# Weight casts of both kinds mixed over slots 5 to 57 of the projections

## What was changed

A table `CAST_AT` gives the cast that each slot issues. There are 48 casts for slots 5 to 57: cast number j goes to slot 5 + 9j // 8. Of each five casts the first and the third are output weights and the other three fp8 weights, until the 16 output weights are through (cast 37, slot 46); the last casts are all fp8. At most one is issued in a slot, and some slots have none. The order within each kind, the semaphores and the rest of the queue stay the same.

```diff
+CAST_AT = {}
+for _j in range(48):
+    _two = _j % 5 in (0, 2) and _j < 40
+    CAST_AT[5 + _j * 9 // 8] = (("wo", sum(1 for i in range(_j) if i % 5 in (0, 2))) if _two
+                                else ("w8", sum(1 for i in range(_j) if i >= 40 or i % 5 not in (0, 2))))
...
-                if 12 <= n < 28:
-                    g.dma_start(whole(wo16_h, n - 12, 128 * SLAB), whole(wout_h, n - 12, 128 * SLAB)).then_inc(q_co, 16)
-                elif 28 <= n < 60:
-                    cast8(n - 28, 0)
+                if n in CAST_AT:
+                    what, i = CAST_AT[n]
+                    if what == "wo":
+                        g.dma_start(whole(wo16_h, i, 128 * SLAB), whole(wout_h, i, 128 * SLAB)).then_inc(q_co, 16)
+                    else:
+                        cast8(i, 0)
```

## The program it belongs to

```python
def _L0_attn_ref(hidden_states, in_proj_w, gate_proj_w, out_proj_w, ...):
    proj = hidden_states @ in_proj_w.T            # 2048 -> 4096
    gate = sigmoid(hidden_states @ gate_proj_w.T) # 2048 -> 4096
    ...
    # 4-tap causal convolution of proj, silu: X; dt = softplus(X . dt_w + dt_b)
    # scan along the sequence: s = exp(dt * A) * s + dt * Bp * X
    y = Cp * states + Dp * X
    return (y.reshape(B, L, INNER) * gate) @ out_proj_w.T

def _quantized_matmul(x, w, scale):
    wq = w.astype(float8_e4m3fn).astype(x.dtype)
    return einsum('bsi,io->bso', x, wq) * scale

def _L0_ffn_ref(x, ...):                          # 2048 -> 6144 -> 2048
    gate = silu(_quantized_matmul(x, gate_w, gate_scale))
    up = _quantized_matmul(x, up_w, up_scale)
    return _quantized_matmul(gate * up, down_w, down_scale)

x = x + layernorm(attn(layernorm(x)))
x = x + layernorm(ffn(layernorm(x)))
```

## Where the time went without the edit

| | before |
|---|---|
| device time, median of 3 runs | 3440.18 us (3429.67 to 3970.84) |
| span of the profiled execution, slowest core (5) | 3438.1 us |
| spans of the other cores in it, 0 to 4, 6, 7 | 3424.9, 3427.4, 3424.4, 3427.2, 3422.8, 3420.1, 3417.9 us |
| TensorE busy in the windows 300 to 520 and 520 to 620 us, core 0 | 220.00 and 100.00 us |
| the same, core 1 | 220.00 and 100.00 us |
| the same, core 3 | 206.91 and 100.00 us |
| the same, core 5 | 220.00 and 86.07 us |
| mean granted TensorE clock, core 5 | 0.974 |
| TensorE busy | 3220.8 us (94%) |
| VectorE busy | 2555.2 us (74%) |
| ScalarE busy | 1082.8 us (31%) |
| GpSimd's DMA queue (software), share of 16 engines | 40.9%, 282.31 MB |
| cast `wo16s<-wout`, issue to landing, median | 16.3 us |
| cast `w8s<-wf` in the projections, issue to landing, median | 11.7 us |

### Profiler output for the unedited kernel

How to read it: one execution, slowest core, us unless ns; L and a number is a source line. 1 busy time by engine, 2 the same in 40 slices (tenths; PEclk the granted TensorE clock), 3 DMA queues, 4 the chain that set the end, 5 groups by cost and what they waited for, 6 DMA issues and landing times.

```text
span 3438.1 us, 47369 instructions; the slowest of 8 cores (3417.9 to 3438.1 us)
## 1 busy us (share of the span) xinstructions
PE 3220.8 (94%) x14580; PEld 1428.5 (42%) x14580; DVE 2555.2 (74%) x3508; ACT 1082.8 (31%) x1203; POOL 362.0 (11%) x514
## 2 busy tenths in 40 slices
PE   5789998999997997888999999999999999999996
PEld 1334443444443443333444444444444444444442
DVE  5777767777776676666777897777688877767775
ACT  3556665666663122212112210111321111101124
POOL 1410000000000120110010001100200000020010
PEclk7889999999999999999999999999999999999998
DMA  8336997878756689776788898653733552372253
GB/s 210 73 59 105 135 143 100 115 98 116 99 107 240 220 262 263 243 228 150 129 163 251 179 185 227 202 117 123 263 135 134 185 190 86 111 257 86 86 192 139
DMA packets 165314, 550.67 MB, mean 160 GB/s; under 512 B 16256, under 2 KB 59312, under 8 KB 128976
## 3 DMA queue, kind: packets, MB, share of 16 engines
q0 software_dynamic: 43680, 282.31, 40.9%
q1 hardware_dynamic: 121392, 265.33, 23.4%
HBM read 512.97 MB, written 179.31 MB: 201 GB/s over the span
## 4 chain that ended last, share of the span: by engine, by line
PE 70%; DVE 10%; DMA 9%; issue 5%; ACT 3%; SPq 1%; POOL 1%; another core or an unknown queue 1%; DVEq 0%; ACTq 0%; POOLq 0%
PE pp L762 49%; PE pp L677 18%; DMA cxs<-eo 4%; DMA XA<-eoL 2%; DMA atb<-ats 2%; DVE cbuf L1118 1%; DVE u L1105 1%; DMA parts<-pbuf 1%; DMA xs<-x 1%; PE pp L770 1%; POOL o L443 1%; DVE drv L1139 1%; PE pp L704 1%; DVE sb L1370 1%; DVE tb L1322 1%
## 5 line engine op out<-in xcount | busy, mean ns | idle before, releaser
L677 PE MATMUL pp<-ln,slab 128*128 128x512 bf16 x4032 | 891.1, 382 | 25.5 <-DVE tails L1121 25.3
L677 PEld LDWEIGHTS pp<-ln,slab 128*128 128x128 bf16 x4032 | 396.5, 98 | 509.7 <-issue 40.7
L762 PE MATMUL pp<-XA,W 128*128 128x512 bf16 x1792 | 431.9, 385 | 38.7 <-DVE tb L1322 33.2
L762 PE MATMUL pp<-XA,wr 128*128 128x512 bf16 x1792 | 429.1, 383 | 20.7 <-DMA XA<-eoL 7.8
L1011 ACT ACTIVATE tb<-pp 128x512 f32<-128x512 f32 x176 | 104.7, 595 | 917.0 <-PE pp L762 916.0
L1118 DVE SCALAR_TENSOR_TENSOR cbuf<-pp,chanv_s,cbuf 128x1021 f32<-128x1021 f32 (+2 forms) x192 | 245.9, 1281 | 129.1 <-ACT cbuf L958 115.0
L762 PEld LDWEIGHTS pp<-XA,W 128*128 128x128 bf16 x1792 | 173.5, 99 | 266.1 <-issue 71.6
L762 PEld LDWEIGHTS pp<-XA,wr 128*128 128x128 bf16 x1792 | 176.2, 99 | 238.9 <-issue 33.4
L762 PE MATMUL pp<-XB,W 128*128 128x512 bf16 x1024 | 248.9, 387 | 23.8 <-DVE tb L1322 23.3
L762 PE MATMUL pp<-XB,wr 128*128 128x512 bf16 x1024 | 245.8, 382 | 14.6 <-DVE XB L1394 10.4
L417 POOL DMA_DIRECT2D wr<-w8s x144 | 78.2, 543 | 1348.2 <-PE pp L762 1295.4
(11 more groups left out here) (156 smaller groups left out, 4006.4 us busy)
## 6 DMA issues: line engine op xcount, KB each, us to landing
wr<-w8s POOLq DMA_DIRECT2D x144, 1024.0 KB, 5.3
parts<-pbuf SPq DMA_DIRECT2D x48, 1024.0 KB, 7.6
rbuf<-parts SPq DMA_DIRECT2D x96, 512.0 KB, 5.6
w8s<-wf POOLq DMA_DIRECT2D x72, 512.0 KB, 11.5
wr<-wo16s POOLq DMA_DIRECT2D x32, 1024.0 KB, 7.4
xs<-x SPq DMA_DIRECT2D x64, 256.0 KB, 10.6
slab<-win POOLq DMA_DIRECT2D x32, 512.0 KB, 8.1
slab<-wgt POOLq DMA_DIRECT2D x32, 512.0 KB, 10.8
```

The costliest lines, as they stand in the source:

```text
L677: last = t.matmul(pp[pj][:, s * HW:(s + 1) * HW], slab[:, col + k * 128:col + (k + 1) * 128], bk(ln1[h], 2 * k + s), start=(k == 0), stop= ...
L762: last = t.matmul(bnk, wt[:, col + k * 128:col + (k + 1) * 128], block(p, k), start=(start and k == 0), stop=(stop and k == 7), skip_group ...
```

## A guess before measuring

TensorE was taken to bound the stretch with the casts. The slowest core's end falling from 3438.1 to 3427.4 us gains 10.7 us; from the median of 3440.18 that gives about 3429.5, predicted as 3430 us, range 3421 to 3444.

## Timing with the edit

Change in run time: +0.76%.

The changed kernel took 3461.9 us (median of five runs, 3452.61 to 3736.96) against 3439.56 us for the kernel before on the same chip: a ratio of 1.0076, 95% interval [1.0056, 1.0095]. It is slower, by 0.8%. In some runs of both kernels the cores of one die had a much lower granted clock; all ratios here leave those runs out, while the medians of all runs contain them, so they are read only as a rough level.

What follows compares the result with a forecast made beforehand.

Steps and rivals of the forecast that it cites:

- DMA would stand near 0.85 throughout, and near 0.9 in slots 5 to 11: DMA share beside the projections once heavy and light casts mix, estimated from 1.02 and 0.78 in the two stretches before.
- What can be gained is only time in which TensorE waits for a late transfer: Behind the last heavy cast TensorE waits 12.8 us; with about 2 us of clock, that core would win about 14.8 us.
- The strongest rival: Casts in slab-load slots, or a never-draining queue, delay cxs stores: two 18 us waits, about 3458 us; no own chance given.
- Mixing takes away the late wait: Behind the last heavy cast, VectorE's 18.0 us wait for a cxs store, and TensorE's 12.8 us behind it, would go.
- A gain of 10.7 us: Whole kernel: with core 5 relieved, the slowest core's end moves from 3438.1 us to core 1's 3427.4 us.
- Everything from 1000 us on stays as it is: The part of the kernel after 1000 us was claimed to be unchanged.

## Afterwards

### Why the prediction was wrong

The main cause: the six casts that the change puts into slots 5 to 10 (a slot is one step of the projections, 64 matmuls) keep GpSimd's DMA queue full, so that one store of the product `eo` to the DRAM scratch `cxs` lands 43.2 to 47.2 us after its issue instead of 2.4 to 3.7 us. VectorE's next product, one slot later, reuses the store's buffer and waits for it, and TensorE stands still behind it for 26.9 to 30.8 us on every core. With the same mixed order kept out of those slots the ratio to the kernel before was 0.9995 [0.9982, 1.0008]; with the change whole, 1.0084 beside it.

- **"DMA would stand near 0.85 throughout, and near 0.9 in slots 5 to 11", so that the early casts cost nothing: this step failed.** The 0.9 itself nearly came out, 0.93 on core 5 from 201 to 280 us, but the sum held no term for casts in slots with a slab load in each, and they cost 26.9 to 30.8 us of TensorE on every core. An average of 0.9 was treated as room to spare, when the question is whether the queue runs dry before the next store. Within it, from 220 to 265 us, the share on core 6 was 1.00 to 1.07, where the kernel before had 0.41 to 0.63, and the store fell into that. (The 0.85 throughout was too high: from 308 to 537 us and from 580 to 1000 us it was 0.74 on core 5.)
- **"What can be gained is only time in which TensorE waits for a late transfer": true, but what can be lost was not searched for in the same way.** The prediction looked at the store that was late before, not at the deadlines of the stores in the new slots. Slots 5 to 9 all use one buffer of `eo`, so the product is ready 8.9 us after the store is issued, where in slots 12 to 59 a store could take 30.8 us (the mixed order there, core 5) without any wait. The late store of the kernel before was the same thing with a longer way: on core 5 the store whose last transfer was issued at 499.35 us took 57.7 us to land, and the product that needed its buffer waited 18.0 us.
- **The strongest rival, casts on top of a slab load in every slot that hold up stores on several cores, is what happened.** Its mechanism was right; that its 3458 us is near the 3461.9 measured is partly luck. It was sized as a second wait of VectorE of 18 us; what came was one wait, of 35.3 to 40.0 us on VectorE and 26.9 to 30.8 us on TensorE, and the two cores where TensorE had the old wait gave it up. The forecast range ended at 3444.
- **Mixing takes away the late wait: right, in the trace.** In two profiled executions of the mixed order in slots 12 to 59, sixteen cores in all, no product waited for a store, where five of eight cores of the kernel before did so, for 4.8 to 42.8 us in total. In slots 12 to 59 the changed kernel had no such wait of TensorE either.
- **A gain of 10.7 us: mis-sized.** Mixing alone was worth nothing that could be measured; its interval ends at 0.9982, about 6 us. The 10.7 us were the difference between the slowest core and the next in one execution. TensorE's 13 us waits stood on two cores only, and on the chip of the ratio 0.9995 the runs behind it lay at 3427.1 to 3441.1 us for the kernel before and at 3423.3 to 3436.4 us for the mixed order.
- **"Everything from 1000 us on stays as it is": right in the main.** From the last start of a projection matmul to the end, the cores took 2371.0 to 2384.0 us before and 2378.7 to 2386.5 us after; single cores moved by up to 12.2 us, some down and some up, for which no cause was found.

The sum that holds: on core 6 a wait of 29.8 us in the projections, and some 1.3 us for the 64 matmuls behind it (15.23 us instead of 13.98, the granted clock having been 0.54 between 280 and 295 us, where TensorE stood still, close to the lower of its levels, 1.2 GHz), is 31.1 us against the 31.0 us by which its projections grew. On the six cores without a wait of TensorE before, the projections grew by 27.8 to 35.4 us. Cores 3 and 5 lost less (15.0 and 15.6 us), as they gave up a wait of some 13 us in exchange.

### What to carry to other kernels

Background transfers are not moved by averages. Look slot by slot at what else goes on their queue, and for each small transfer that somebody waits for, measure how long its consumer leaves it; the place with the shortest such time, here the start of the pipeline where five slots in a row use one of the two buffers, gets no background load. A small transfer on a queue of its own is not protected by that: give the heavy queue gaps in which it runs dry.

### What the runs showed of the hardware

With GpSimd's queue empty or nearly so, the transfers of `eo` in the same store landed 2.3 to 3.7 us after their issue, and after 43.2 to 47.2 us with it full, with nearly equal numbers of packets from both queues in between. A packet of the store took about 0.05 us; the one of the other queue beside it took 0.39 us in a slab load and 4.1 us in a cast to fp8. When that queue ran dry, the last 136 packets went within 3 us. Moving two of the early casts brought the landing down to 2.7 us; with one slab load a slot later it was 30.1 us. The kind of cast mattered less: five heavy ones gave 33.0 us of wait where two heavy and three light gave 26.9, both on core 0.
